# Cross attention's exponentials kept in the PSUM score banks, with new orders at the start, in the first pairs and in the second norm

## The edit

In cross attention ACT writes the exponentials back into the score bank that it read. DVE sums them there and multiplies from there into the SBUF buffer. So the scores of pair t+2 now wait for the normalisation of pair t, and the wait for a free buffer moves from ACT to DVE.

Besides, orders change. At the start: three more warm-up products, the transpose of pair 0's maxima one value product later on TensorE, DVE's `combine(0)` ahead of a weight split, POOL's first bias addition earlier. In the pairs: in pair 0 the scans move back by one place or more; the first addition of the sums moves on DVE behind the third maxima (in pair 0: to between the first two). In the second norm: rows are added as soon as their tile is done, the third tile is finished ahead of the fourth, the context's value product is split around the second half's transposes, the context keys' rotation precedes the second half's columns, the cosine parts of two queries precede their sine parts, and POOL adds the second bias in two halves.

```diff
-WARM_START = (28, 2)
+WARM_START = (31, 2)
@@ tensor
-                    if t == -1 and step == 5:
+                    if t == -1 and step == 6:
                         turn_top(0)
...
-                if not t:
-                    scan(1, 1)
                 job(t, 1)
                 if more:
-                    scan(t + 1, 2)
+                    scan(t + 1, 2 if t else 1)
                 scores(t, 1)
                 if more:
-                    scan(t + 1, 3)
+                    scan(t + 1, 3 if t else 2)
                 job(t, 2)
+                if not t:
+                    scan(1, 3)
...
-            context_product(6, m.wkc).then_inc(s.ck_mm.sem, 1)
+            context_product(6, m.wkc, 0)
+            context_product(6, m.wkc, 1).then_inc(s.ck_mm.sem, 1)
             pe.wait_ge(*s.o_lo.at(HP - 1))
             output((0, 1), (HP - 2, HP - 1))
-            output((2,), range(HP - 2))
+            output((2,), range(HP))
             pe.wait_ge(*s.ck_rows.at(0))
             turn_context_rows(6, m.c_kt).then_inc(s.ck_turned.sem, 1)
-            output((3,), range(HP // 2 - 1))
             turn_half(0)
-            output((2,), (HP - 2, HP - 1))
-            output((3,), range(HP // 2 - 1, HP))
+            output((3,), range(HP))
             for t in range(HALF_FIRST):
                 queries(t, 0)
             pe.wait_ge(*s.wvc_in.at(0))
-            context_product(7, m.wvc).then_inc(s.cv_mm.sem, 1)
+            context_product(7, m.wvc, 0)
             turn_half(1)
-            pe.wait_ge(*s.cv_rows.at(0))
-            pe.wait_ge(*s.ck_read.at(0))
-            turn_context_rows(6, m.c_vt).then_inc(s.cv_turned.sem, 1)
+            context_product(7, m.wvc, 1).then_inc(s.cv_mm.sem, 1)
             def cross_score(t):
                 pe.wait_ge(*rotated(t))
-                if s.x_exp.due(t - 2):
-                    pe.wait_ge(*s.x_exp.at(t - 2))
+                if s.x_norm.due(t - 2):
+                    pe.wait_ge(*s.x_norm.at(t - 2))
...
+                if t + AHEAD == 1:
+                    pe.wait_ge(*s.cv_rows.at(0))
+                    pe.wait_ge(*s.ck_read.at(0))
+                    turn_context_rows(6, m.c_vt).then_inc(s.cv_turned.sem, 1)
@@ scalar
             modulate_half(0)
+            modulate_half(1)
             act.wait_ge(*s.cv_mm.at(0))
             copy(m.c_vt[:], bank(7)).then_inc(s.cv_rows.sem, 1)
-            modulate_half(1)
...
-                    if s.p_turned.due(t - P_BUFS):
-                        act.wait_ge(*s.p_turned.at(t - P_BUFS))
-                            last = nc.scalar.activation(cp_buf(t)[:, qt, h], cross_scores(t)[:, qt, h], ACT.Exp,
+                            last = nc.scalar.activation(cross_scores(t)[:, qt, h], cross_scores(t)[:, qt, h], ACT.Exp,
@@ vector
+                    if step == 4 and t == -1:
+                        combine(0)
                     if step == 4 and real(t + 3):
                         low_qk(t + 3)
-                    if step == 4 and t == -1:
-                        combine(0)
...
                 top(t + 1, 0)
+                if not t:
+                    add(0, 1)
                 top(t + 1, 1)
                 if t:
                     add(t - 1, KT - 1)
-                if rotates:
+                top(t + 1, 2)
+                if t and rotates:
                     add(t, 1)
-                top(t + 1, 2)
...
-            for g in range(2):
-                half_statistics(g)
-                half_normalised(g)
-                half_columns(g)
+            new_row(0, 0)
+            new_row(0, 1)
+            half_moments(0)
+            half_normalised(0)
+            new_row(0, 2)
+            half_columns(0)
+            new_row(0, 3)
+            half_moments(1)
+            half_normalised(1)
...
                 tensor(diagonal(m.c_keys, h), m.c_z[HEADS[h]], m.c_z_sw[HEADS[h]], ALU.add).then_inc(s.ck_rope.sem, 1)
+            half_columns(1)
...
-                    nc.vector.tensor_reduce(by_row(m.s_sum[n % 2]), segments(cp_buf(n)), AX.X, ALU.add).then_inc(s.x_total.sem, 1)
+                    nc.vector.tensor_reduce(by_row(m.s_sum[n % 2]), segments(cross_scores(n)), AX.X, ALU.add).then_inc(s.x_total.sem, 1)
...
-                    tensor(segments(cp_buf(n)), segments(cp_buf(n)), spread(m.s_sum[n % 2]), ALU.mult).then_inc(s.x_norm.sem, 1)
-                for n in rotate_at.get(t, (t + ROPE_AHEAD,)):
-                    if real(n):
-                        rotate(n)
+                    if s.p_turned.due(n - P_BUFS):
+                        dve.wait_ge(*s.p_turned.at(n - P_BUFS))
+                    tensor(segments(cp_buf(n)), segments(cross_scores(n)), spread(m.s_sum[n % 2]), ALU.mult).then_inc(s.x_norm.sem, 1)
+                rotated_now = [n for n in rotate_at.get(t, (t + ROPE_AHEAD,)) if real(n)]
+                for n in rotated_now:
+                    rotate_cosine(n)
+                for n in rotated_now:
+                    rotate_early(n)
@@ gpsimd
-                    if t == 0 and step == 0:
+                    if t == -1 and step == 0:
...
                         tensor(m.x[:], m.x[:], rows(m.bo1), ALU.add).then_inc(s.x_bias.sem, 1)
...
             half_power(0)
+            pool.wait_ge(*s.ln_xn.at(2, 2))
+            pool.wait_ge(*s.late_bias_in.at(0))
+            tensor(m.x[:, 0:2], m.x[:, 0:2], rows(m.bo2, 2), ALU.add).then_inc(s.x_bias.sem, 1)
...
             half_power(1)
-            pool.wait_ge(*s.ln_xn.at(2))
-            pool.wait_ge(*s.late_bias_in.at(0))
-            pool.wait_ge(*s.ck_rope.at(0))
-            tensor(m.x[:], m.x[:], rows(m.bo2), ALU.add).then_inc(s.x_bias.sem, 1)
+            pool.wait_ge(*s.half_low.at(1))
+            tensor(m.x[:, 2:4], m.x[:, 2:4], rows(m.bo2, 2), ALU.add).then_inc(s.x_bias.sem, 1)
```

More of the change, by code:

```diff
@@ L369, in _ @@
             sp.wait_ge(*s.pv.at(HP - 1, 2))
-            sp.dma_start(m.wo2[:], io["ca_wo"].rearrange("(h p) d -> p h d", p=P)).then_inc(s.wo2_in.sem, 16)
             for tile, name in ((m.bo2, "ca_bo"), (m.b2, "ff_b2")):
                 sp.dma_start(tile[:], io[name].partition_broadcast(P)).then_inc(s.late_bias_in.sem, 16)
+            sp.dma_start(m.wo2[:], io["ca_wo"].rearrange("(h p) d -> p h d", p=P)).then_inc(s.wo2_in.sem, 16)
             sp.wait_ge(*s.pv.at(HP - 1))
@@ L635, in _, with context_product @@
             pe.wait_ge(*s.o_lo.at(HP - 3))
[L637 to L642, removed]
+            def context_product(n, weights, k):
+                for half in range(2):
+                    mm = nc.tensor.matmul(bank(n)[HEADS[half]], m.c_y[0:KW[k], k, HEADS[half]],
+                                          weights[0:KW[k], k, half * HALF:(half + 1) * HALF], start=(k == 0), stop=(k == 1))
                 return mm
@@ L1299, in _, with new_row, half_moments @@
             low_outputs(HP - 1)
-            def half_statistics(g):
-                r, a = divmod(g, 2)
[L1304 to L1309, removed]
+            def new_row(r, j):
+                if j == 0:
+                    dve.wait_ge(*s.x_bias.at(2 * r))
+                dve.wait_ge(*s.out_mm.at(r, j + 1))
+                tensor(m.x[:, j], acc(r, j), m.x[:, j], ALU.add).then_inc(s.x_new.sem, 1)
+                row_statistics(2 + r, j)
+            def half_moments(g):
+                r, a = divmod(g, 2)
                 for j in half_tiles(a):
@@ L1340, in low_w2, with rotate_cosine @@
                 tensor(m.w2_lo[:, rows], m.w2_raw[:, rows], as_f32(m.w2_hi[:, rows]), ALU.subtract).then_inc(s.w2_lo.sem, 1)
-            def rotate(n):
+            def rotate_cosine(n):
                 u = n % Z_BUFS
@@ L1348, in rotate, with rotate_early @@
                 tensor(m.cq[n % Q_BUFS][:], m.cz[u][:], m.cos[:, 0:HALF], ALU.mult).then_inc(s.q_cos.sem, 1)
+            def rotate_early(n):
+                u = n % Z_BUFS
                 if n < EARLY_ROPES:
@@ L1402, in _ @@
             low_w2(1)
-            half_statistics(2)
+            new_row(1, 0)
+            new_row(1, 1)
+            half_moments(2)
             low_w2(2)
@@ L1407, in _ @@
             half_columns(2)
-            half_statistics(3)
+            new_row(1, 2)
+            new_row(1, 3)
+            half_moments(3)
             for n in range(2 * TILES):
@@ L1425, in _ @@
             tensor = lambda out_, a, b, op: nc.gpsimd.tensor_tensor(out_, a, b, op)
-            rows = lambda bias: bias[:].unsqueeze(1).to_broadcast([P, QT, D])
+            rows = lambda bias, n=QT: bias[:].unsqueeze(1).to_broadcast([P, n, D])
             def half_power(g):
@@ L1468, in _ @@
                         add(t, step)
-                    if t == 0 and step == 0:
+                    if t == -1 and step == 0:
                         pool.wait_ge(*s.bias_in.at(0))
                         pool.wait_ge(*s.ln_xn.at(0))
+                        pool.wait_ge(*s.rope.at(0))
                         tensor(m.x[:], m.x[:], rows(m.bo1), ALU.add).then_inc(s.x_bias.sem, 1)
```

## The program it belongs to

```python
attn_in = adaln(x, cond, ln1...)                 # x: 4 x 1024 x 256
x = attn(attn_in, attn_in, sa_wq, sa_wkv, sa_wo, sa_bo) + x      # 16 heads of 64, rope on q and k
cross_in = adaln(x, cond, ln1...)
ctx_n = ln(context, ca_lnc...)                   # context: 4 x 64 x 192
x = attn(cross_in, ctx_n, ca_wq, ca_wkv, ca_wo, ca_bo) + x       # 64 keys
ffn_in = adaln(x, cond, ln2...)
x = gelu(ffn_in @ ff_w1 + ff_b1) @ ff_w2 + ff_b2 + x             # 256 -> 1024 -> 256
```

## The kernel as it stood

| | us |
|---|---|
| time, median of 3 runs | 345.16 (345.0 to 345.77) |
| the profiled execution's own time | 345.55 |
| its span (slowest core, core 1; cores 339.6 to 343.8) | 343.8 |
| TensorE busy | 326.0 (95%) |
| DVE busy | 262.4 (76%) |
| ACT busy | 176.4 (51%) |
| POOL busy | 169.8 (49%) |

### Its profile

The page is one execution under the profiler, slowest core; times in us unless marked ns, Lnnn a source line. Parts: engine busy times, 40 slices in busy tenths (PEclk is TensorE's granted clock), DMA queues, the critical chain, the costliest instruction groups (busy, mean ns, idle before and its releaser), DMA issues.

```text
span 343.8 us, 4858 instructions; the slowest of 8 cores (339.6 to 343.8 us)
## 1 busy us (share of the span) xinstructions
PE 326.0 (95%) x1771; PEld 197.0 (57%) x1771; DVE 262.4 (76%) x355; ACT 176.4 (51%) x298; POOL 169.8 (49%) x121
## 2 busy tenths in 40 slices
PE   8889998899899999999999899899999989899996
PEld 6758765444534543544445434343369668777996
DVE  2577778678787897996996996759966688987752
ACT  1344633554544555545555455568421458773763
POOL 0114224279769679679579588680102145601210
PEclk9999998999999999999999999999999999999999
DMA  6962011041151141111211100800075031000000
GB/s 188 234 234 92 31 61 32 31 158 42 46 184 33 62 184 33 61 63 34 83 41 33 67 26 8 269 3 31 1 166 173 16 128 71 34 0 2 0 33 31
DMA packets 15635, 25.94 MB, mean 75 GB/s; under 512 B 4462, under 2 KB 8686, under 8 KB 15228
## 3 DMA queue, kind: packets, MB, share of 16 engines
q1 hardware_dynamic: 15324, 25.56, 23.2%
q10 hardware_dynamic: 288, 0.07, 0.1%
HBM read 16.40 MB, written 0.58 MB: 49 GB/s over the span
## 4 chain that ended last, share of the span: by engine, by line
PE 54%; POOL 18%; DVE 9%; issue 8%; DMA 7%; ACT 2%; SPq 1%; POOLq 0%; DVEq 0%; ACTq 0%
POOL sums L1425 13%; PE banks L494 9%; PE banks L481 8%; PE banks L431 5%; PE banks L447 4%; POOL z_swap L1425 4%; DMA wv_raw<-in_w_v 4%; PE banks L541 3%; PE banks L783 3%; PE banks L796 3%; PE banks L462 3%; PE banks L738 3%; PE banks L476 2%; DVE maxima L1153 2%; PE banks L677 2%
## 5 line engine op out<-in xcount | busy, mean ns | idle before, releaser
L1425 POOL TENSOR_TENSOR sums<-sums,probs 128x512 f32<-128x512 f32 x70 | 100.6, 1457 | 7.9 <-DVE sums L1054 3.7
L1153 DVE TENSOR_REDUCE maxima<-banks 128x2 f32<-128x1024 f32 x64 | 77.9, 1221 | 25.9 <-PE banks L462 25.8
L882 ACT ACTIVATE probs<-banks 128x1024 f32<-128x1024 f32 x64 | 63.0, 1022 | 55.1 <-PE banks L481 54.5
L1425 POOL TENSOR_TENSOR z_swap<-z_swap,sin 128x512 f32<-128x512 f32 x24 | 40.4, 1697 | 56.1 <-DMA z_swap<-z 56.1
L494 PE MATMUL banks<-probs,values 128*64 128x512 f32 x256 | 61.5, 600 | 0.0
L481 PE MATMUL banks<-turned 64*128 64x512 f32 x256 | 60.1, 588 | 0.0
L462 PE MATMUL banks<-k_hi,q_hi 64*128 64x512 f32 x128 | 36.6, 576 | 5.4 <-DVE maxima L1153 5.2
L481 PEld LDWEIGHTS banks<-turned 64*128 64x128 f32 x256 | 24.3, 185 | 18.0 <-issue 15.3
L494 PEld LDWEIGHTS banks<-probs,values 128*64 128x64 f32 x256 | 16.4, 136 | 31.3 <-issue 28.4
L462 PEld LDWEIGHTS banks<-k_hi,q_hi 64*128 64x128 f32 x128 | 11.8, 184 | 38.8 <-DVE maxima L1153 23.5
L1425 POOL TENSOR_TENSOR ln_rstd<-ln_var_eps,minus_half 128x2 f32<-128x2 f32 (+1 forms) x6 | 5.3, 886 | 50.0 <-DVE ln_var_eps L1315 31.6
(11 more groups left out here) (160 smaller groups left out, 612.3 us busy)
## 6 DMA issues: line engine op xcount, KB each, us to landing
z_swap<-z SPq DMA_DIRECT2D x16, 256.0 KB, 2.4
wqk_raw<-in_w_qk SPq DMA_DIRECT2D x8, 256.0 KB, 2.6
z_swap<-z SPq DMA_DIRECT2D x16, 128.0 KB, 2.0
w_raw<-in_ff_w SPq DMA_DIRECT2D x2, 1024.0 KB, 9.2
cross_z_swap<-cross_z SPq DMA_DIRECT2D x16, 128.0 KB, 2.1
divisor<-inv_d SPq DMA_DIRECT2D x14, 128.0 KB, 2.9
gate_weights<-in_gate_w SPq DMA_DIRECT2D x2, 512.0 KB, 8.9
wv_raw<-in_w_v SPq DMA_DIRECT2D x2, 512.0 KB, 11.0
```

The lines of the kernel that those rows point to most:

```text
L882: nc.scalar.activation(m.probs[n % PROBS][:].rearrange("p h n -> p (h n)"), banks[:, 2 * (kt % 2):2 * (kt % 2) + 2].rearrange("p h n -> p ...
L1153: nc.vector.tensor_reduce(m.maxima[:, :, qt, half:half + 1], banks[:, scan_banks(p, n):scan_banks(p, n) + 2], AX.X, ALU.max) \
L1425: tensor = lambda out_, a, b, op: nc.gpsimd.tensor_tensor(out_, a, b, op)
```

## Timing with the edit

New time over old: 1.0068, so slower.

The changed kernel takes 347.38 us (median of 11 runs) against 345.16 us before: a ratio of 1.0068, with a 95% interval of 1.0044 to 1.0092. The ratio makes the changed kernel about 2.3 us slower (the medians differ by 2.2 us). The profiled execution took 347.22 us; its slowest core, core 5, has a span of 345.4 us.

What follows compares the result with a forecast made beforehand. The prediction took TensorE as busy 95% of the span, so time is won where it waits. From 345.2 us it took 3.2 us and added 1.5 us for cross attention: 343.5 us, range 340.0 to 346.6 us.

Steps and rivals of the forecast that it cites:

- The first scores come earlier: Up to cross attention: 3.2 us from filled TensorE waits and an earlier start of later pairs, plus 1.2 us at the first scores.
- orders at the start and in the first pairs: Start and first pair: a value product and moved scans fill TensorE waits of about 4.0 us, 3.2 us of it counted.
- undisturbed first sine product: Cross attention: with POOL's bias addition earlier, the product falls from 1.87 towards 0.69 us; first scores gain 1.2 us.
- The moved additions of the later pairs count as nothing: Later self attention pairs: moving the additions of the sums on DVE was taken to cost nothing.
- The normalisation takes 0.69 us from PSUM: Cross attention: the normalisation, slowed to 1.73 us at 293.40, should take 0.69 us every time when it reads PSUM.
- The serial round: Cross attention: scores wait for the normalisation two pairs earlier; steps grow from 2.31 to 3.44 us, five steps lose 2.7 us.
- The strongest way to the other side: Self attention pairs: POOL and DMA exchanges set the pace, pair 0's gain is lost, 346.8 us; slower by over 0.2% had 0.21.

## Afterwards

### Why the prediction was wrong

The change kept cross attention's exponentials in the two score banks, where they were summed and normalised, and reordered work at the start, in the pairs and in the second norm. The forecast was 343.5 us, 1.7 us faster; the kernel became 2.3 us slower (347.38 us). The main cause is the write-back: a score bank is free only once its pair is normalised, so with two banks the scores of pair t+2 wait for the normalisation of pair t, and TensorE stands still. On cores 4 to 7, which kept a mean clock of 0.985 or more, the write-back put alone into the kernel before costs 4.6 us, and the changed kernel without it is 4.2 us faster than with it, and 3.1 us faster than the kernel before.

- *The first scores come earlier.* The forecast counted 3.2 us won by orders at the start and in the first pairs and 1.2 us by an undisturbed first sine product, 4.4 us. Measured: 3.6 us (median of the cores). The sine product did fall from 1.87 to 0.69 us. TensorE's waits for the row maxima (1.7 us) and for the scans (2.3 us, of which 1.0 us lay in the second pair, at 93 us) went, and DVE wrote the negated maxima of pair 2, the mark of that pair, 4.3 us earlier than before.
- *The moved additions of the later pairs count as nothing.* This step failed: they took back part of that lead of 4.3 us, which was 2.7 us at pair 7. With DVE's first addition put back ahead of the third maxima, pairs 1 to 7 took 147.2 us, and with it behind them 148.7 us, on cores with the same granted clock: 1.5 us that the sum had at nothing.
- *The normalisation takes 0.69 us from PSUM.* Right: 0.69 us each time, where it took up to 1.74 us from SBUF while POOL worked. In this kernel it was worth nothing, since DVE now waits for the scores instead; where a third score bank took that wait away, the last three steps took 7.9 us against 8.75 before.
- *The serial round.* This is the step that failed most, by its size. The forecast saw the wait and put the round at 3.44 us (measured 3.57 us) but counted it only for the last five steps, from the normalisation of pair 2 to that of pair 7: 17.2 us instead of 14.5, 2.7 us lost. These five took 18.0 to 18.1 us at full clock, the first of them 4.37 us, and more was lost ahead of them. Measured from first to last scores: 4.1 to 4.8 us lost on cores at full clock, 5.6 to 5.9 us where the clock fell, 5.3 us between the medians. With a third bank for pairs 4 and 7 the last three steps shrank from 11.4 to 7.9 us while all work stayed in PSUM, so it is the wait for the bank and not the place. These are the normalisations of pairs 2, 3 and 7 in the changed kernel (core 4):

```profile
286.85 0.69 DVE L1052 TENSOR_TENSOR cross_probs<-banks,cross_sum 128x512 f32<-128x512 f32 x1
...
291.22 0.69 DVE L1052 TENSOR_TENSOR cross_probs<-banks,cross_sum 128x512 f32<-128x512 f32 x1
...
304.86 0.69 DVE L1052 TENSOR_TENSOR cross_probs<-banks,cross_sum 128x512 f32<-128x512 f32 x1
```

- *What the term left out, first part.* The round starts sooner. The normalisation of pair 1 was late whatever DVE did, because ACT's exponentials of pair 1 stand behind its copy of the folded values. Before, the scores of pair 3 waited 0.75 us for the end of these exponentials; now they wait for the sum and the normalisation behind them as well, 2.2 us, and 1.7 us are lost before pair 3. On three of the eight cores half of the wait or more falls ahead of pair 2's scores instead. ACT's timeline in the changed kernel (core 4; start, duration, instruction, idle before it) shows it; the maxima of pair 1 were ready at 277.2 us:

```profile
278.80 1.88 ACT L813 ACTIVATE values_times_wo<-banks 128x2048 f32<-128x2048 f32 x1 [0.42 <-PE banks L727]
280.57 1.71 ACT L1014 ACTIVATE banks<-banks,cross_max 128x64 f32<-128x64 f32 x8
```

- *What it left out, second part.* TensorE lost its clock behind the wait on some cores. Behind that wait of 2.2 us, four of eight cores were granted 0.50 of full speed (1.2 GHz), and their next step took 5.24 to 5.28 us instead of 3.70, 1.5 us more. The slowest core sets the time, but there a core whose clock held was at most 0.5 us shorter. The Trainium skill, "TensorE: Matmul & The Clock Gate", section "What's actually happening", says that the array's clock is halved by a gate which follows how busy the array has lately been; the trace agrees in the level (0.50), and shows equal waits (2.22 and 2.25 us) with and without a fall.
- *The strongest way to the other side* was named as pairs that swallow the gain, leaving the round at 346.8 us (345.2 and 1.5 us make 346.7). The time came out near it, but for another reason, and that is luck: most of the gain held (3.6 us of 4.4), and the round cost double.

### What to carry to other kernels

Before work is moved into a buffer that another engine must refill, count how many steps the buffer is held and how many buffers there are, and write down the loop that closes (here scores, maxima, sum, normalisation with two banks); compare it, from the first step on, with the pace of before. An instruction that gets faster is worth nothing if its input now waits. Look then for whoever was late at little cost: ACT's late exponentials cost 0.75 us of waiting before, and 2.2 us once the bank hung on the work behind them. And price every reorder, also one that looks neutral: one addition behind one scan cost 1.5 us over the pairs.

### What the runs showed of the hardware

- A DVE product of 128 x 512 with both inputs in SBUF took up to 1.9 us while POOL worked (the normalisation as a rule 1.73 us) and 0.69 us otherwise; with one input in PSUM it took 0.69 us each time, POOL busy or not. The Trainium skill, "SBUF — State Buffer", section "Who interferes with whom", says that a DVE instruction with two SBUF inputs contends with POOL's reads, and one with at most one SBUF input, outside the 2-port modes, does not; the trace agrees.
- Exponentials written to PSUM took as long as those written to SBUF: as a rule 1.71 to 1.73 us for the eight of a pair, against 1.74 us.
- Equal waits of TensorE did not have equal effects on its clock. In one profile of the changed kernel it fell to 0.50 behind a single wait of 2.25 us on four cores and held behind one of 2.22 us on core 4; in another it fell on five cores and held behind 2.25 us on core 3. On the two cores of each where the wait came in two parts of 1.1 to 1.2 us, a pair apart, it held.
